# A WKV and mixture-of-experts kernel: reciprocals by logarithm and exponential in the first unit, one exponential of k per later unit, and weight splits at other steps

**Profile.** One profiled execution on the slowest core, in us unless ns is written; L12 is line 12 of the kernel. 1 busy time (PEld: TensorE's weight loads), 2 busy tenths in 40 slices (PEclk: granted clock), 3 DMA queues, 4 the chain that ended last, 5 costly groups with the idle time before them and its releaser, 6 DMA issues.

```text
span 414.1 us, 5865 instructions
## 1 busy us (share of the span) xinstructions
PE 396.0 (96%) x1959; PEld 332.0 (80%) x1959; DVE 252.9 (61%) x508; ACT 172.9 (42%) x305; POOL 208.8 (50%) x186
## 2 busy tenths in 40 slices
PE   2898999899999999999999999999999999999996
PEld 1688989688888788888888788888888888888884
DVE  6997546797545666998545656998545533333242
ACT  5653677653633227232533237233534223232321
POOL 5895686799653434745234444845224233232322
PEclk9999999899999999999999999999999999999999
DMA  6565341355133451122133451122132321221211
GB/s 200 182 190 164 97 131 50 117 204 175 54 116 113 157 177 52 51 78 77 52 109 119 158 179 51 51 78 76 53 104 79 106 73 59 69 64 64 68 59 51
DMA packets 23245, 42.49 MB, mean 103 GB/s; under 512 B 3512, under 2 KB 6656, under 8 KB 23216
## 3 DMA queue, kind: packets, MB, share of 16 engines
q1 hardware_dynamic: 18192, 29.52, 22.6%
q10 hardware_dynamic: 5024, 12.61, 9.1%
HBM read 39.87 MB, written 2.25 MB: 102 GB/s over the span
## 4 chain that ended last, share of the span: by engine, by line
PE 80%; POOL 7%; DVE 4%; ACT 3%; DMA 3%; issue 2%; DVEq 0%; SPq 0%; ACTq 0%; POOLq 0%
PE ps_gate L420 9%; PE ps_y L424 9%; PE ps_y L421 9%; PE ps_y L420 9%; PE ps_up L420 9%; PE ps_up L421 9%; PE ps_gate L421 8%; PE ps_gate L424 8%; PE ps_up L424 8%; POOL w_lo L903 3%; PE ps_mix L487 1%; DMA cw_rows<-e_cw 1%; POOL norm L911 1%; POOL a_lo L958 1%; DMA cw_b<-cw_rows 1%
## 5 line engine op out<-in xcount | busy, mean ns | idle before, releaser
L958 POOL TENSOR_TENSOR a_lo<-a,a_hi 128x512 fp32r<-128x512 f32 (+1 forms) x98 | 128.0, 1307 | 192.1 <-ACT a_hi L824 192.0
L1241 DVE TENSOR_TENSOR ps_up<-a,ps_up 128x512 f32<-128x512 f32 (+1 forms) x92 | 59.8, 650 | 125.3 <-PE ps_up L424 110.1
L824 ACT CAST a_hi<-a 128x512 fp32r<-128x512 f32 (+1 forms) x98 | 56.5, 576 | 179.1 <-DVE a L1244 172.8
L420 PE MATMUL ps_gate<-h_hi,w_hi 128*128 128x512 f32 (+1 forms) x196 | 73.6, 380 | 2.0 <-POOL w_lo L903 1.3
L420 PE MATMUL ps_y<-a_hi,w_hi 128*128 128x512 f32 (+1 forms) x196 | 71.2, 368 | 1.0 <-ACT a_hi L824 1.0
L420 PE MATMUL ps_up<-h_hi,w_hi 128*128 128x512 f32 (+1 forms) x196 | 72.0, 372 | 0.2 <-DVE a L1244 0.2
L421 PE MATMUL ps_gate<-h_hi,w_lo 128*128 128x512 f32 (+1 forms) x196 | 71.7, 370 | 0.0
L811 ACT ACTIVATE a<-ps_gate 128x512 f32<-128x512 f32 (+1 forms) x98 | 54.1, 553 | 41.8 <-PE ps_gate L424 40.2
L421 PE MATMUL ps_up<-h_hi,w_lo 128*128 128x512 f32 (+1 forms) x196 | 71.4, 369 | 0.0
L421 PE MATMUL ps_y<-a_hi,w_lo 128*128 128x512 f32 (+1 forms) x196 | 71.1, 367 | 0.0
L1244 DVE TENSOR_TENSOR a<-ps_up,cw_b 128x512 f32<-128x512 f32 (+1 forms) x92 | 59.9, 651 | 6.5 <-DMA cw_b<-cw_rows 3.5
(11 more groups left out here) (123 smaller groups left out, 386.4 us busy)
## 6 DMA issues: line engine op xcount, KB each, us to landing
cw_b<-cw_rows SPq DMA_DIRECT2D x29, 256.0 KB, 3.1
w_raw<-w_all ACTq DMA_DIRECT2D x12, 384.0 KB, 3.5
w_raw<-w_all SPq DMA_DIRECT2D x10, 384.0 KB, 3.9
cw_b<-cw_rows SPq DMA_DIRECT2D x14, 224.0 KB, 2.9
cw_b<-cw_rows SPq DMA_DIRECT2D x14, 192.0 KB, 2.8
cw_b<-cw_rows SPq DMA_DIRECT2D x14, 160.0 KB, 2.5
cw_b<-cw_rows SPq DMA_DIRECT2D x17, 128.0 KB, 2.9
out<-x_x SPq DMA_DIRECT2D x8, 256.0 KB, 2.5
```

Of the source, the lines that this page charges most:

```text
L420: nc.tensor.matmul(dst, w[0], m_hi, start=start, stop=False)
L824: nc.scalar.copy(a_hi[:, n % 2, 0:w], a32[:, n % 2, 0:w]).then_inc(a_hi_ready.sem, 1)
L958: nc.gpsimd.tensor_tensor(a_lo[:, n % 2, 0:w], a32[:, n % 2, 0:w], a_hi[:, n % 2, 0:w].bitcast(F32), ALU.subtract).then_inc(a_lo_ready.sem, 1)
L1241: nc.vector.tensor_tensor(up, a, up, ALU.mult).then_inc(gu_ready.sem, 1)
```

**Timings so far.**

| what | before |
|---|---|
| median of 3 runs | 415.42 us (413.49 to 415.82) |
| profiled execution, its own time | 415.87 us |
| its span in the profile | 414.1 us |
| PE busy | 396.0 us (96%), mean granted clock 0.996 |
| DVE busy | 252.9 us (61%) |
| POOL busy | 208.8 us (50%) |
| ACT busy | 172.9 us (42%) |

**Computes.**

```python
def step(carry, kv_t):              # per channel, k = layernorm(x), v = ctx_2048
    aa, bb, pp = carry
    kt, vt = kv_t
    ww = u + kt
    q = jnp.maximum(pp, ww)
    e1 = jnp.exp(pp - q)
    e2 = jnp.exp(ww - q)
    y_t = (e1 * aa + e2 * vt) / (e1 * bb + e2)
    ...
x = x + jnp.tanh(g_xattn[0]) * wkv          # x1
h = layernorm(x)
...
for e in range(E):                          # E = 16, the 6 best experts have cw > 0
    g = h @ w_gate[e].T
    u = h @ w_up[e].T
    out = jax.nn.silu(g) * u @ w_down[e].T
    y = y + cw[:, e:e + 1] * out
x = x + jnp.tanh(g_ffn[0]) * y
```

**Modification.**

- Unit 0: VectorE's two reciprocals of the denominators (128x254 each) become a logarithm and an exponential with scale -1 on ScalarE (one instruction each for both sequences), and one Newton step on VectorE (two multiplies, two scalar_tensor_tensor). The step leaves the quotient with its sign turned, so tanh of the gate is taken with a minus.
- Units 2 to 4: ScalarE takes one exponential of k for each half of the channels instead of two with different biases. The other terms come from it by per-channel factors: the denominator's own term and the numerator's own term are ScalarE multiplies (Identity with a scale), the factor on the past sums is in VectorE's scalar_tensor_tensor. GpSimd multiplies by v once instead of twice.
- Unit 2's step 15 has multiplies where it had two exponentials. Some later parts stand at other steps.
- Tiles 7 to 11 and 13 to 15 are split at earlier steps. In the head, ScalarE's split of tile 0 stands behind the exponentials of unit 1, and GpSimd's split of tile 1 behind the inverse deviation of unit 0.
- ScalarE has four more small instructions at the start (a tanh, a logarithm and two exponentials of at most 128x2); the logarithm stands ahead of the two exponentials.

```diff
-SPLITS = {7: 4, 8: 5, 9: 7, 10: 9, 11: 10, 12: 12, 13: 19, 14: 20, 15: 21, 16: 22, 17: 23, 18: 24, 19: 25, 20: 26, 21: 27}
+SPLITS = {7: 3, 8: 4, 9: 5, 10: 7, 11: 9, 12: 12, 13: 17, 14: 18, 15: 20, 16: 22, 17: 23, 18: 24, 19: 25, 20: 26, 21: 27}
...
-    "k_rows_out": (None, 2), "k_rows_in": (None, 2), "k_make": (None, 4), "exps": (13, None), "own_exps": (15, None),
-    "late_exps": (None, 5), "new_sums_0": (15, 6), "new_sums_1": (15, 6), "load_x": (15, 2), "weigh_0": (15, 7),
-    "weigh_1": (16, 7), "weigh_new_0": (17, 6), "weigh_new_1": (18, 6), "denominator_0": (17, 7),
-    "denominator_1": (17, 7), "weighed_sums_0": (18, 8), "weighed_sums_1": (19, 8),
-    "numerator": (21, 10), "quotient_0": (22, 11),
+    "k_rows_out": (None, 2), "k_rows_in": (None, 2), "k_make": (None, 4), "exps": (13, None), "late_exps": (None, 5),
+    "own_terms": (15, 6), "new_sums_0": (15, 6), "new_sums_1": (15, 6), "load_x": (15, 2), "weigh_0": (15, 6),
+    "weigh_1": (16, 7), "denominator_0": (16, 7), "denominator_1": (16, 7), "own_weighed": (18, 8),
+    "weighed_sums_0": (18, 8), "weighed_sums_1": (19, 8), "numerator": (21, 10),
+    "quotient_0": (22, 11),
...
-INVERT = ({17: (0,), 18: (1,), 19: (2,), 20: (3, 4), 21: (5,), 22: (6, 7)},
+INVERT = ({17: (0,), 19: (1,), 20: (2, 3), 21: (4, 5), 22: (6,), 23: (7,)},
...
             def turn_x1(u):
                 b = UNITS[u][0]
-                pe.wait_ge(e2_ready.sem, e2_ready.at(u)) if u >= 2 else pe.wait_ge(e2_copied.sem, e2_copied.at(1))
+                if u < 2:
+                    pe.wait_ge(e2_copied.sem, e2_copied.at(1))
...
             def new_exps(u):
+
                 act.wait_ge(k_turned.sem, k_turned.at(u))
                 for c in range(CC):
-                    nc.scalar.activation(chan(e1_h)[:, c, :], ps_mix[:, c, :], ACT.Exp,
-                                         bias=minus_u[:, c:c + 1]).then_inc(e1_ready.sem, 1)
-
-            def own_exps(u):
-                act.wait_ge(cw_stored.sem, cw_stored.at(u - 1))
-                for c in range(CC):
-                    nc.scalar.activation(chan(e2_cw)[:, c, :], ps_mix[:, c, :], ACT.Exp,
-                                         bias=u_min[:, c:c + 1]).then_inc(e2_ready.sem, 1)
+                    nc.scalar.activation(chan(e1_h)[:, c, :], ps_mix[:, c, :], ACT.Exp).then_inc(e1_ready.sem, 1)
+
+            def late_exps(u):
+                for c in range(CC):
+                    act.wait_ge(k_made.sem, k_made.at(u, c + 1))
+                    nc.scalar.activation(chan(e1_h)[:, c, :], chan(e1_h)[:, c, :], ACT.Exp).then_inc(e1_ready.sem, 1)
+
+            def own_terms(u):
+
+                act.wait_ge(e1_ready.sem, e1_ready.at(u))
+                for c in range(CC):
+                    nc.scalar.activation(chan(xk_den)[:, c, :], chan(e1_h)[:, c, :], ACT.Identity,
+                                         scale=own_scale[:, c:c + 1]).then_inc(own_ready.sem, 1)
+
+            def own_weighed_terms(u):
+                act.wait_ge(own_ready.sem, own_ready.at(u))
+                for c in range(CC):
+                    act.wait_ge(sum_b.sem, sum_b.at(u, c + 1))
+                    act.wait_ge(ev_ready.sem, ev_ready.at(u, c + 1))
+                    nc.scalar.activation(chan(e1_h)[:, c, :], chan(num_y)[:, c, :], ACT.Identity,
+                                         scale=own_scale[:, c:c + 1]).then_inc(own_weighed.sem, 1)
...
+            def first_guess():
+
+                act.wait_ge(den_first.sem, CC)
+                nc.scalar.activation(first_unit(ps_up), first_unit(den0), ACT.Ln).then_inc(log_first.sem, 1)
+                act.wait_ge(log_first.sem, 1)
+                nc.scalar.activation(first_unit(ps_up), first_unit(ps_up), ACT.Exp, scale=-1.0
+                                     ).then_inc(guess_first.sem, 1)
...
-            def late_exps(u):
-
-                act.wait_ge(cw_stored.sem, cw_stored.at(u - 1))
-                for c in range(CC):
-                    act.wait_ge(k_made.sem, k_made.at(u, c + 1))
-                    nc.scalar.activation(chan(e2_cw)[:, c, :], chan(e1_h)[:, c, :], ACT.Exp,
-                                         bias=u_min[:, c:c + 1]).then_inc(e2_ready.sem, 1)
-                for c in range(CC):
-                    nc.scalar.activation(chan(e1_h)[:, c, :], chan(e1_h)[:, c, :], ACT.Exp,
-                                         bias=minus_u[:, c:c + 1]).then_inc(e1_ready.sem, 1)
...
+            nc.scalar.activation(minus_g[:, :], g_raw[:, 0:1], ACT.Tanh, scale=-1.0)
...
+            nc.scalar.activation(log_decay[:, :], decay_col[:, 0, 0:1], ACT.Ln)
             act.wait_ge(u_ready.sem, 2)
+            nc.scalar.activation(past_scale[:, :], minus_u[:, :], ACT.Exp).then_inc(scales_ready.sem, 1)
+            nc.scalar.activation(own_scale[:, :], u_min[:, :], ACT.Exp).then_inc(scales_ready.sem, 1)
             head_exps(0)
             normalise(1, xk, xk, k_mrs, k_norm, range(seq0(1), seq0(1) + runs_of(1)))
-            split_w(0)
+            first_guess()
             head_exps(1)
-            for j in range(1, STAGE + 1):
+            for j in range(STAGE + 1):
                 split_w(j)
...
-                if due("own_exps", n):
-                    u = due("own_exps", n)
-                    silu(n + 1)
-                    silu(n + 2)
-                    round_a(n + 1)
-                    early_silu, early_a = n + 2, n + 1
-                    own_exps(u)
-                    first_steps(u)
+                if due("own_terms", n):
+                    u = due("own_terms", n)
+                    act.wait_ge(scales_ready.sem, 2)
+                    if u == 2:
+                        silu(n + 1)
+                        silu(n + 2)
+                        early_silu = n + 2
+                    own_terms(u)
+                    if u == 2:
+                        round_a(n + 1)
+                        early_a = n + 1
+                        first_steps(u)
+                if due("own_weighed", n):
+                    own_weighed_terms(due("own_weighed", n))
...
-            def weigh_v_new(u, c):
-                pool.wait_ge(v_in.sem, v_in.at(u))
-                pool.wait_ge(e2_ready.sem, e2_ready.at(u, c + 1))
-                pool.wait_ge(x1_new.sem, x1_new.at(u - 1))
-                nc.gpsimd.tensor_tensor(chan(num_y)[:, c, :], chan(e2_cw)[:, c, :], chan(v_a)[:, c, :],
-                                        ALU.mult).then_inc(ev2_ready.sem, 1)
-
             def weigh_v(u, c):
                 pool.wait_ge(v_in.sem, v_in.at(u))
-                pool.wait_ge(sum_b.sem, sum_b.at(u, c + 1))
-                nc.gpsimd.tensor_tensor(chan(e1_h)[:, c, :], chan(e1_h)[:, c, :], chan(v_a)[:, c, :],
+                pool.wait_ge(e1_ready.sem, e1_ready.at(u, c + 1))
+                pool.wait_ge(x1_new.sem, x1_new.at(u - 1))
+                nc.gpsimd.tensor_tensor(chan(num_y)[:, c, :], chan(e1_h)[:, c, :], chan(v_a)[:, c, :],
...
             split_w(0)
+            inverse_deviation(0, h_mv, h_eps, h_rs)
             split_w(1)
-            inverse_deviation(0, h_mv, h_eps, h_rs)
             for c in range(CC):
...
             def denominator(u, c):
                 dve.wait_ge(sum_b.sem, sum_b.at(u, c + 1))
-                dve.wait_ge(e2_ready.sem, e2_ready.at(u, c + 1))
-                nc.vector.tensor_tensor(runs(xk_den)[:, c, :, 1:STEPS], runs(b_h)[:, c, :, 0:STEPS - 1],
-                                        runs(e2_cw)[:, c, :, 1:STEPS], ALU.add).then_inc(den_ready.sem, 1)
+                dve.wait_ge(scales_ready.sem, 2)
+                dve.wait_ge(own_ready.sem, own_ready.at(u, c + 1))
+                den = runs(xk_den)[:, c, :, 1:STEPS]
+                nc.vector.scalar_tensor_tensor(den, runs(b_h)[:, c, :, 0:STEPS - 1], past_scale[:, c:c + 1], den,
+                                               ALU.mult, ALU.add).then_inc(den_ready.sem, 1)
...
             def numerator(u):
-                dve.wait_ge(ev2_ready.sem, ev2_ready.at(u))
-                dve.wait_ge(sum_a.sem, sum_a.at(u))
-                nc.vector.tensor_tensor(seqs(num_y)[:, :, 1:STEPS], seqs(b_h)[:, :, 0:STEPS - 1],
-                                        seqs(num_y)[:, :, 1:STEPS], ALU.add).then_inc(num_ready.sem, CC)
+
+                for c in range(CC):
+                    dve.wait_ge(own_weighed.sem, own_weighed.at(u, c + 1))
+                    dve.wait_ge(sum_a.sem, sum_a.at(u, c + 1))
+                    nc.vector.scalar_tensor_tensor(runs(num_y)[:, c, :, 1:STEPS], runs(b_h)[:, c, :, 0:STEPS - 1],
+                                                   past_scale[:, c:c + 1], runs(e1_h)[:, c, :, 1:STEPS],
+                                                   ALU.mult, ALU.add).then_inc(num_ready.sem, 1)
...
-            def head_invert(u, i):
-                den = one_seq(den0, u, i, 1)
-                dve.wait_ge(den_first.sem, CC) if u == 0 else dve.wait_ge(den_ready.sem, den_ready.at(u))
```

(79 more changed lines are left out.)

**Predicted.** The prediction took TensorE, busy 96% of the span, to bound the kernel. Its terms, -2.8 (unit 2's exponentials), -1.2 (low weight part) and +0.4 (head), summed to -3.6 us, so 411.8 us, range 409.5 to 414.3 us.

**Outcome.** The kernel now needs 1.6% more time.

| kernel | median | range | runs | ratio to the kernel before, 95% interval |
|---|---|---|---|---|
| before | 414.46 us | 413.13 to 415.82 | 4 | 1 |
| after | 420.59 us | 420.03 to 421.60 | 4 | 1.0161 (1.0128 to 1.0193) |

The change makes the kernel 6.1 us slower. The profiled execution of after took 421.60 us, its span is 419.4 us. Executions of the kernel before spread over 3.8 us (412.95 to 416.78 us in all runs of this study, spans 411.2 to 415.0), and the profiled one, 415.87 us, is among the longer; so the spans of the two traces differ by 5.3 us and the medians by 6.1. A further 0.4 us lies outside the spans: time less span is 421.6 - 419.4 = 2.2 us after and 415.87 - 414.1 = 1.8 us before.

What follows compares the result with a forecast made beforehand.

Steps and rivals of the forecast that it cites:

- The head: First unit's start: unit 0 ready about 1 us earlier, but lost in the wait for cw_b; 0.4 us slower.
- the forecast of 0.5 us: In the head: the Newton step starts about 0.5 us late behind ScalarE.
- that of about 1 us: In the head: unit 0 is ready about 1 us earlier.
- The slower case: Head: unshared table costs three loads, 3.8 us, later store 2 us; about 417.6 us; slower by over 0.5%: 0.05.
- The moved order of the splits: In the head: looser order of GpSimd's splits makes the store of cw 0.3 to 0.6 us later.
- The hole behind unit 2's second pair of exponentials: End of unit 2's exponentials: multiplies needing no other table recover 2.8 of 3.3 us of idle time and low clock.
- the later units' changes: Later units: fewer exponentials and GpSimd multiplies lie where TensorE is fully busy, and bring nothing.
- TensorE's wait for a low weight part: At 41.11 us: splitting that tile a step earlier saves 1.2 us of a 1.27 us wait.

**Why the prediction was wrong.**

The prediction was 411.8 us (409.5 to 414.3), 3.6 us faster; the kernel took 420.59 us where it took 414.46 before, 6.1 us slower. It summed three terms. The main cause is table loads on ScalarE ahead of the first unit's logarithm and exponential: with three of them gone, and nothing else changed, the kernel took 416.13 us.

**The head, forecast at +0.4 us: this is the step that failed, and the main cause of the result.** The prediction took it that the logarithm and the exponential in the first unit share a loaded table, costed only the operations, and expected the guess about 0.5 us late. The compiler put a table load of 1.28 us ahead of each change between exponential and logarithm, four in the head (5.49, 7.00, 11.04 and 12.95 us). ScalarE's guess was ready at 14.8 us, VectorE waited 2.74 us for it, and the Newton step began at 14.85 us where the first reciprocal had begun at 11.11. The loss then went two ways. Unit 0's x1 and h came later, and TensorE's first matmul on weights started at 24.26 instead of 20.94 us. And ScalarE's first weight split, now behind the guess, moved from 10.12 to 16.87 us; GpSimd idled 4.18 us for that, its sixth split ended at 32.06 instead of 27.40 us, and the transfer that stores cw stands behind it in the queue: 32.46 instead of 27.80 us. Tile 0 was 4.1 us late and the first tile that needs cw_b 6.2 us.

With one line that loads a table for both functions ahead of the first logarithm, the time fell by 4.5 of the 6.1 us, for three loads that are 3.84 us of ScalarE. The Newton step then began 0.43 us later than the reciprocal had, and unit 0 was ready 1.6 us earlier: without the loads the forecast of 0.5 us holds, and that of about 1 us was somewhat low. With the reciprocals and the old order of the splits back the kernel took 415.70 us.

The slower case had been named rightly, three loads of 1.28 us and 2 us for a later store, but with a chance of 5%. At 417.6 us it was 3.0 us too small. It kept the two gains below, 4.0 us together, and the kernel with the reciprocals and the old order back, which has all the rest of the change, shows no gain at all.

**The moved order of the splits** was seen in the prediction as worth 0.3 to 0.6 us of delay for the store of cw. With the loads in front of it it is worth more: the old order alone, with the loads left in, gave 418.13 us, 2.5 us less than after. Only 1.06 us of that is an earlier store; the rest is a store that landed sooner (3.0 us of waiting and not 5.3), for which no run shows the reason. The losses overlap; loads and order together are worth 4.8 us (415.77 us with both mended), the whole head 4.9 us.

**The hole behind unit 2's second pair of exponentials, forecast at -2.8 us.** The mechanism was right at the place: between the tiles 13 and 18 the kernel after wins 7.18 - 4.25 = 2.9 us, and both loads there are gone. What failed is that the gain was booked as kept. With the later units' part of the change alone the tiles came 2.8 us sooner up to tile 21, and then TensorE waited 2.50 us for x1 of unit 2, which was ready at 97.49 us, about where it had been (97.06). VectorE sets that time: it was busy 28.57 of 30 us between 70 and 100 us (26.07 before), since in that trace the denominators take 2.08 us and not 1.29 and the numerator 3.35 and not 1.20, and the reciprocals stand at later steps. That part alone took 416.39 us, 1.0032 times before with an interval of 0.9996 to 1.0067: no gain. The prediction also said that the later units' changes bring nothing where TensorE is busy; it did not see that they cost VectorE time where its slack was 1.3 us.

The size rested on one trace as well: 1.7 of its 3.3 us were low clock, which leaves a mean granted clock of 0.996 over the span. In 18 of the 38 executions of the kernel before that were timed beside the experiments the mean is 1.000, so they have no such stretch. The 2.9 us between these tiles is measured against the same execution that the 2.8 us were read from, and says nothing of those 18.

**TensorE's wait for a low weight part, forecast at -1.2 us.** The wait of 1.27 us is gone in the kernel after and comes back (1.3 us) with the old steps of the splits. It was not the last wait there: TensorE stood 0.31 us for unit 1's h just behind it, and stands 1.52 us for it now, so 1.58 us of waiting became 1.52, and nothing was won. The granted clock fell to 0.50 behind it in that execution, and the lag grew by 1.0 us; three other kernels have the same wait of 1.51 us, busy 0.49 to 0.52 of 2 us, with the clock at 1.00, so neither the wait nor the steps are shown to cause that. Splitting earlier also issues the next weight load, at 38.22 us, beside the spreading of cw: with the old steps cw_b was used at 42.77 and not at 43.76 us. By tile 13 the kernel with the new steps is 2.0 us behind the one with the old, which unit 2's x1, later in time than TensorE in either kernel, mostly hides: 420.19 us with the old steps, 420.59 with the new, no difference beyond the noise.

The whole stands as: 4.9 us of the 6.1 in the head, most of it from the loads, and the two gains of 2.8 and 1.2 us given back at the next wait. With the reciprocals and the old order back the kernel is 1.0022 times before (0.9997 to 1.0046), which is not told from no effect; the remaining 1.2 us of the 6.1 are within that and the 0.4 us by which the kernel before differs from lot to lot. About 0.4 us of the difference between the two profiled executions lies outside their spans (2.2 against 1.8 us); two kernels without any logarithm but with the later units' part had 1.9 to 2.0 us. What this is was not isolated. Also open is how the shares of VectorE's longer operations and of its reciprocals' later steps divide in the delay of x1: no run changed one without the other.

**What to carry to other kernels.**

Before moving a function to ScalarE, look at which table is loaded on both sides of it, count a load (1.28 us here) at each change, and if one table holds both functions, ask for it by name and see in the trace that the loads are gone. A gain at one wait is worth only the slack up to the next: here TensorE won 2.8 us and met VectorE, busy 95% of that stretch, 1.3 us further on. A stretch of low clock in one trace is no fixed cost: look at the granted clock of the other executions before counting it as time to be won. An engine that is moved back in its order (a weight split behind a guess) delays whatever stands behind it in another engine's order and then in a queue; follow that chain to its end before it is costed as a small delay.

**What the runs showed of the hardware.**

A table load took 1.28 us each time, with the next instruction 1.29 us after the load's start and the load within 0.02 us of the end of the instruction before it. The Trainium skill, "ScalarE: Activation LUTs", section "What ACT_TABLE_LOAD costs", gives 1283 ns for the load, and the trace agrees; the further 1380 ns of drain that it adds does not show between these back-to-back instructions: from 9.92 + 1.10 = 11.02 us to the logarithm's start at 12.33 us is 1.31 us.

An addition of 128x508 on VectorE took 0.65 us (two in 1.29), a scalar_tensor_tensor of the same shape with a per-channel factor 1.04 us (two in 2.08) for unit 2's denominators, and from 0.88 (two in 1.76) to 1.68 us (two in 3.35) for its numerator. GpSimd's product of 128x512 took 1.28 us in the kernel before while VectorE stood (76.39 us), and 2.20 us while VectorE ran a scan (79.44 us). VectorE's product of 128x254 took 0.41 us in the kernel with the old steps of the splits (38.99 us) and 2.07 us in the kernel after (38.98 us), where a split of GpSimd's runs beside it.

Executions of one kernel differed by up to 4.5 us (413.73 to 418.19) at mean granted clocks of 0.995 to 1.0, and ten runs left an interval of 0.35% on either side, 1.5 us.

The granted clock fell to 0.67 and then 0.50 behind a stretch in which TensorE was busy 0.50 of 2 us, in the kernel after; it stayed at 1.00 behind the same wait, busy 0.49 of 2 us, in the kernel with the old order of the splits, and behind a wait of 2.50 us in the kernel with the later units' part alone. In 18 of 38 executions of the kernel before the mean granted clock was 1.000, in the others 0.992 to 0.998.
